# Expert weights split in eight chunks by two teams of engines, and attention's first operands loaded in the expert stage

## The diff under test

The weights are split in 8 chunks of 2 experts. ScalarE and VectorE do the first four as before, GpSimd does both parts of the last four, with the gathers of pairs 4 to 7 between them. TensorE waits, at each pair, for the chunk of that pair's expert. The mask copies of GpSimd come one for each four pairs in the gather loop, with one buffer in place of two. All loads for the first sequence's stacks, with their constant rows, are issued by SyncE in the expert stage, between the stores of y behind pair 7 and the rest. The constant rows are made in the stage of the shared expert. The diff, cut to its core:

```diff
+            nc.gpsimd.memset(keep["select"][:], 1.0).then_inc(select_made, 1)
+            nc.gpsimd.memset(keep["minus"][:], -1.0)
+            pool.wait_ge(select_made, 1)
+            nc.gpsimd.affine_select(out=keep["select"][:], in_=keep["select"][:], compare_op=ALU.is_equal, fill=0.0,
+                                    base=0, pattern=[[1, M], [0, sh.BS]], channel_multiplier=-1)
...
-    def gpsimd(self, pool):
+    def gpsimd(self, pool, b):
         nc, sh = self.nc, self.sh
-        pool.wait_ge(self.bias_ready, 1)
-        for b in range(sh.B):
-            if b >= 2:
-                pool.wait_ge(self.rows_stored[b % 2], 16 * (b // 2))
-            nc.gpsimd.tensor_copy(self.rows[b % 2][:],
-                                  self.bias[:, b, :].unsqueeze(2).broadcast_to([P, sh.M, sh.BS])).then_inc(self.rows_ready, 1)
-
-    def sync(self, sp):
-        for b in range(self.sh.B):
-            sp.wait_ge(self.rows_ready, b + 1)
-            sp.dma_start(self.dram["mask"][b], self.rows[b % 2][:].rearrange("p n c -> p (n c)")).then_inc(
-                self.rows_stored[b % 2], 16)
-
-    def sync_end(self, sp):
-        for i in range(2):
-            sp.wait_ge(self.rows_stored[i], 16 * (self.sh.B // 2))
+        if past(b, 1):
+            pool.wait_ge(self.rows_stored, 16 * b)
+        nc.gpsimd.tensor_copy(self.rows[:].unsqueeze(1), self.bias[:, bass.ds(b, 1), :].unsqueeze(3).broadcast_to(
+            [P, 1, sh.M, sh.BS])).then_inc(self.rows_ready, 1)
+
+    def sync(self, sp, b):
+        at, ready = (b, b + 1) if isinstance(b, int) else (sp.snap(b), sp.snap(b + 1))
+        sp.wait_ge(self.rows_ready, ready)
+        sp.dma_start(self.dram["mask"][bass.ds(at, 1)].rearrange("o p n -> (o p) n"),
+                     self.rows[:].rearrange("p n c -> p (n c)")).then_inc(self.rows_stored, 16)
...
-    WC = 4
+    WC = 2
+    HALF = E // WC // 2
...
-                    sp.wait_ge(w_low, c - 1)
+                    sp.wait_ge(w_done, c - 1)
...
+            def load_stack():
+                for g in range(KD):
+                    for r in range(2):
+                        q, k = (dram["qk"][s, 0, g].rearrange("x (d r j) n -> r x d (j n)", r=2, j=4)[r] for s in range(2))
+                        rows = lambda s, at, n: stack0[s][64 * r + at:64 * r + at + n, 4 * g:4 * g + 4, :].rearrange(
+                            "p j n -> p (j n)")
+                        sp.dma_start(rows(0, 0, sh.HD), q[0]).then_inc(stack_here, 16)
+                        sp.dma_start(rows(0, sh.HD, 2 * sh.HD), q).then_inc(stack_here, 16)
+                        sp.dma_start(rows(1, 0, 2 * sh.HD), k).then_inc(stack_here, 16)
+                        sp.dma_start(rows(1, 2 * sh.HD, sh.HD), k[0]).then_inc(stack_here, 16)
+                mask0, top0 = 3 * sh.HD, 3 * sh.HD + sh.M
+                for r in range(2):
+                    mask = dram["mask"][0].rearrange("(r m j) n -> r m j n", r=2, j=sh.H // 2)[r]
+                    sp.dma_start(stack0[1][64 * r + mask0:64 * r + top0, :, :], mask).then_inc(stack_here, 16)
+                    sp.dma_start(stack0[0][64 * r + mask0:64 * r + top0, :, :],
+                                 keep["select"][:].unsqueeze(1).broadcast_to([sh.M, sh.H // 2, sh.N])).then_inc(stack_here, 16)
+                    sp.dma_start(stack0[1][64 * r + top0:64 * r + top0 + 2, :, :],
+                                 keep["minus"][:].unsqueeze(1).broadcast_to([2, sh.H // 2, sh.N])).then_inc(stack_here, 16)
+
+            for p in range(2 * U):
+                step(p, p)
+            choice.sync(sp, 0)
+            sp.wait_ge(choice.rows_stored, 16)
+            sp.wait_ge(w_done, CHUNKS)
+            load_stack()
+            with sp.Fori(2, PAIRS // U - 1) as h:
+                for i in range(U):
+                    step(U * h + i, i)
+                choice.sync(sp, h - 1)
+            for p in range(PAIRS - U, PAIRS):
+                step(p, p)
+            sp.wait_ge(choice.rows_stored, 16 * sh.B)
+            sp.wait_ge(stack_here, 16 * (4 * KD * 2 + 6))
             for i in range(2):
                 sp.wait_ge(y_stored[i], 16 * (PAIRS // 2))
-            choice.sync_end(sp)
...
+            def split(c):
+                i, experts = c % 2, slice(c * WC, (c + 1) * WC)
+                pool.wait_ge(w_here[i], (2 * WC + 1) * 16 * (c // 2 + 1))
+                nc.gpsimd.tensor_copy(w_part[0][:, experts].rearrange("p e k f -> p (e k f)"),
+                                      w_in[i][:].rearrange("p e k g f -> p (e k g f)")).then_inc(w_late, 1)
+                nc.gpsimd.tensor_copy(wd_part[0][:, experts], wd_in[i][:]).then_inc(w_late, 1)
+                pool.wait_ge(w_late, 2 * (c - HALF) + 2)
+                pool.wait_ge(w_done, c)
+                nc.gpsimd.tensor_tensor(w_part[1][:, experts].rearrange("p e k f -> p (e k f)"),
+                                        w_in[i][:].rearrange("p e k g f -> p (e k g f)"),
+                                        f32(w_part[0][:, experts]).rearrange("p e k f -> p (e k f)"),
+                                        ALU.subtract)
+                nc.gpsimd.tensor_tensor(wd_part[1][:, experts], wd_in[i][:], f32(wd_part[0][:, experts]),
+                                        ALU.subtract).then_inc(w_done, 1)
+
             for p in range(U):
                 step(p, p)
-            choice.gpsimd(pool)
-            with pool.Fori(1, PAIRS // U) as h:
+            pool.wait_ge(choice.score_in_psum, 1)
+            split(HALF)
+            split(HALF + 1)
+            for p in range(U, U + 2):
+                step(p, p % U)
+            split(HALF + 2)
+            split(HALF + 3)
+            for p in range(U + 2, 2 * U):
+                step(p, p % U)
+            pool.wait_ge(choice.bias_ready, 1)
+            choice.gpsimd(pool, 0)
+            with pool.Fori(2, PAIRS // U - 1) as h:
                 for i in range(U):
                     step(U * h + i, i)
+                choice.gpsimd(pool, h - 1)
+            for p in range(PAIRS - U, PAIRS):
+                step(p, p % U)
 
         @block.scalar
         def _(act):
-            for c in range(CHUNKS):
+            for c in range(HALF):
...
         def _(dve):
             choice.vector_own(dve)
-            for c in range(CHUNKS):
-                if c == 2:
-                    choice.vector_pick(dve)
...
+            choice.vector_pick(dve)
...
+                pe.wait_ge(w_done, pe.snap(experts[1] // WC + 1, min_val=1, max_val=CHUNKS))
...
-                if p == 1:
-
-                    pe.wait_ge(w_low, CHUNKS)
...
-        stack = [[sb(f"stack{s}{i}", [P, PAIRS, N], F32R) for i in range(2)] for s in range(2)]
+        stack = [[keep["stack0"][s], sb(f"stack{s}1", [P, PAIRS, N], F32R)] for s in range(2)]
...
-            def load_consts(i):
-                for r in range(2):
-                    sp.dma_start(f32(stack[0][i][64 * r + MASK0:64 * r + TOP0, :, :]),
-                                 o_unit[0][0:M, :].unsqueeze(1).broadcast_to([M, PAIRS, N])).then_inc(const_rows[i], 16)
-                    sp.dma_start(f32(stack[1][i][64 * r + TOP0:64 * r + ROWS, :, :]),
-                                 o_unit[1][0:2, :].unsqueeze(1).broadcast_to([2, PAIRS, N])).then_inc(const_rows[i], 16)
-
-            load_stack(0, 0)
-            sp.wait_ge(consts, 3)
-            load_consts(0)
             load_v(0)
-            load_stack(0, 1)
             top_rows(0)
-            load_consts(1)
+            for r in range(2):
+                sp.dma_start(f32(stack[0][1][64 * r + MASK0:64 * r + TOP0, :, :]),
+                             keep["select"][:].unsqueeze(1).broadcast_to([M, PAIRS, N])).then_inc(const_rows, 16)
+                sp.dma_start(f32(stack[1][1][64 * r + TOP0:64 * r + ROWS, :, :]),
+                             keep["minus"][:].unsqueeze(1).broadcast_to([2, PAIRS, N])).then_inc(const_rows, 16)
             load_v(1)
...
-            nc.gpsimd.memset(o_unit[0][0:M, :], 1.0).then_inc(consts, 1)
-            nc.gpsimd.memset(o_unit[1][0:2, :], -1.0).then_inc(consts, 1)
             nc.gpsimd.memset(vx[:], 0.0).then_inc(staged, 1)
-            pool.wait_ge(consts, 2)
-            nc.gpsimd.affine_select(out=o_unit[0][0:M, :], in_=o_unit[0][0:M, :], compare_op=ALU.is_equal, fill=0.0,
-                                    base=0, pattern=[[1, M], [0, BS]], channel_multiplier=-1).then_inc(consts, 1)
...
-                    pe.wait_ge(stack_here[b % 2][q // 2], LOADS * (b // 2 + 1))
-                    if b < 2 and q == 0:
-                        pe.wait_ge(const_rows[b], 16 * 4)
+                    if b >= 1:
+                        pe.wait_ge(stack_here[b % 2][q // 2], LOADS * ((b + 1) // 2))
+                    if b == 1 and q == 0:
```

(30 more changed lines are left out.)

## The computation

```python
xn = layernorm(x)
# attention: 16 heads of 16 features; blocks of 64 tokens, 8 x 8 of them
c = einsum(block_mean(q), block_mean(k)) * SCALE        # 8 x 8 scores of blocks, per head
block_mask = (c >= max(c, axis=-1)) | eye(8)            # k_keep is max(1, round(0.4)) = 1
scores = where(repeat(block_mask, 64, 64), q @ k.T * SCALE, -inf)
attn = softmax(scores) @ v @ proj_w.T + proj_b
# feed-forward: 16 experts (256 -> 128 -> 256), the best two of each token, and one shared expert
shared = silu(xn @ Sg) * (xn @ Su) @ Sd
probs = softmax(xn @ Wr); topk_p, topk_i = top_k(probs, 2)
routed = sum over e of (silu(xn @ Wg[e]) * (xn @ Wu[e]) @ Wd[e]) * c[:, e]
out = x + attn + routed + shared
```

## Where the time went without the edit

| | before |
|---|---|
| median of 3 runs | 1674.94 us |
| the profiled execution's own time | 1677.51 us |
| its span in the profile | 1675.8 us |
| TensorE busy | 1397.4 us (83%) |
| VectorE busy | 1190.7 us (71%) |
| ScalarE busy | 848.7 us (51%) |
| GpSimd busy | 552.5 us (33%) |
| mean granted TensorE clock | 0.938 |
| first weight load of the expert stage issued | 487.33 us |
| gathers before the mask copies end | 502.0 us |
| last result store of the expert stage issued | 778.95 us |
| first load of attention issued | 781.18 us |

### One profiled run, no edit

How to read it: one execution, slowest core, us unless ns; L and a number is a source line. 1 busy time by engine, 2 the same in 40 slices (tenths; PEclk the granted TensorE clock), 3 DMA queues, 4 the chain that set the end, 5 groups by cost and what they waited for, 6 DMA issues and landing times.

```text
span 1675.8 us, 26277 instructions
## 1 busy us (share of the span) xinstructions
PE 1397.4 (83%) x8792; PEld 833.8 (50%) x8793; DVE 1190.7 (71%) x1655; ACT 848.7 (51%) x1199; POOL 552.5 (33%) x600
## 2 busy tenths in 40 slices
PE   5631999999983899984559999999999999999996
PEld 2211888888873888883213333333333333333333
DVE  5766777777754455552638888888888888888871
ACT  2211333333323555552237766776766676776764
POOL 2100222222223666662023333343333333333360
PEclk9975999999985999998579999999999999999998
DMA  5612555555465555557746556656555656555510
GB/s 171 194 37 72 176 176 176 188 182 184 172 223 189 152 163 163 164 153 125 112 82 121 113 114 132 128 110 135 115 114 123 131 110 131 119 119 114 113 52 26
DMA packets 137076, 225.18 MB, mean 134 GB/s; under 512 B 17496, under 2 KB 98520, under 8 KB 130328
## 3 DMA queue, kind: packets, MB, share of 16 engines
q1 hardware_dynamic: 123928, 188.29, 44.0%
q0 software_dynamic: 13056, 35.67, 8.6%
HBM read 132.01 MB, written 90.18 MB: 133 GB/s over the span
## 4 chain that ended last, share of the span: by engine, by line
PE 40%; ACT 6%; DMA 2%; DVE 2%; SPq 2%; issue 1%; another core or an unknown queue 0%; DVEq 0%; ACTq 0%
PE at_ps_pv L1566 14%; PE at_ring L1554 11%; PE at_ring L1541 9%; ACT at_pt L1417 5%; PE at_ps_w L469 3%; DVE at_top L1464 2%; PE at_ps_w L1584 1%; DMA at_stack<-at_top_part 1%; PE at_ps_w L1594 1%; DMA at_stack<-at_o_unit 1%; PE at_ps_w L1577 1%; SPq L1302 0%; SPq L1322 0%; SPq L1324 0%
## 5 line engine op out<-in xcount | busy, mean ns | idle before, releaser
L1464 DVE TENSOR_REDUCE at_top<-at_ring 128x2 f32<-128x1024 f32 x512 | 620.8, 1221 | 140.1 <-PE at_ring L1541 130.9
L1417 ACT ACTIVATE at_pt<-at_ring 128x1024 f32<-128x1024 f32 x512 | 509.0, 1025 | 259.6 <-PE at_ring L1554 244.9
L1554 PE MATMUL at_ring<-at_stack 58*128 58x512 f32 x1024 | 251.9, 497 | 41.9 <-DMA at_stack<-at_top_part 20.0
L1566 PE MATMUL at_ps_pv<-at_pt,at_vx 128*32 128x512 f32 x2048 | 276.5, 612 | 5.5 <-ACT at_pt L1417 2.0
L1541 PE MATMUL at_ring<-at_stack 56*128 56x512 f32 x1024 | 232.2, 451 | 55.1 <-DMA at_stack<-at_o_unit 26.3
L1554 PEld LDWEIGHTS at_ring<-at_stack 58*128 58x128 f32 x1024 | 96.2, 185 | 276.0 <-issue 124.0
L1375 POOL COPY at_vx<-at_v_raw 128x256 f32<-128x256 f32 x64 | 25.1, 395 | 515.5 <-PE at_ps_pv L1566 492.6
L1541 PEld LDWEIGHTS at_ring<-at_stack 56*128 56x128 f32 x1024 | 100.1, 191 | 153.0 <-ACT at_pt L1417 99.7
L1023 POOL DMA_INDIRECT ex_xg<-scratch_xn,ex_stage x144 | 139.4, 968 | 81.2 <-POOL ex_stage L1017 48.7
L1384 POOL DMA_INDIRECT at_yg<-scratch_y,at_stage x128 | 122.5, 957 | 39.8 <-issue 31.3
L469 PE MATMUL sh_ps_gu<-sh_xh,sh_w_part 128*128 128x512 f32 x256 | 85.1, 404 | 38.3 <-DVE sh_xl L664 38.3
(11 more groups left out here) (187 smaller groups left out, 2312.7 us busy)
## 6 DMA issues: line engine op xcount, KB each, us to landing
scratch_qk<-sh_qk_part SPq DMA_DIRECT2D x128, 256.0 KB, 2.4
at_stack<-scratch_qk SPq DMA_DIRECT2D x128, 256.0 KB
scratch_y<-ex_y SPq DMA_DIRECT2D x72, 256.0 KB
at_stack<-scratch_qk SPq DMA_DIRECT2D x128, 128.0 KB
x_in<-in_x SPq DMA_DIRECT2D x16, 512.0 KB, 4.7
scratch_xn<-xn SPq DMA_DIRECT2D x16, 512.0 KB, 3.2
sh_part<-in_x SPq DMA_DIRECT2D x16, 512.0 KB, 4.3
scratch_v<-sh_v_out SPq DMA_DIRECT2D x16, 512.0 KB, 3.4
```

Of the source, the lines that this page charges most:

```text
L1417: nc.scalar.activation(pt[t][:, pi], ring[place["st", k] % RING][:], ACT.Exp, scale=float(HD) ** -0.5).then_inc(exp_ready, 1)
L1464: v.tensor_reduce(top[u % 2][:].rearrange("p (r c) -> p r c", r=2)[:, :, 4 * pi + t], ring[place["s", k] % RING][:], AX, ALU.max).then_inc ...
L1554: last = nc.tensor.matmul(ring[place["st", k] % RING][:, r, :], stack[1][b % 2][rows, 2 * q + pi, t * P:(t + 1) * P], stack[0][b % 2][rows ...
L1566: last = nc.tensor.matmul(ps_pv[32 * i:32 * i + 32, :], vx[:, t, 4 * (u % Q) + i, :], pt[t][:, i % 2, i // 2, :], start=(t == 0), stop=(t ...
```

## On the chip

Change in run time: +5.9%.

The changed kernel takes 1776.57 us (1773.66 to 1779.55, 8 runs) where the kernel before took 1676.64 us (1674.39 to 1680.84, 8 runs): ratio 1.0594, 95% interval 1.058 to 1.0608. It is 100 us slower, and 1666 us was forecast.

What follows compares the result with a forecast made beforehand. The prediction took GpSimd's gathers to set the pace of the expert loop. Its terms, -22 us for attention's loads, +6 us for GpSimd's work and +7 us for the burst, gave -9 us: 1666 us, range 1651 to 1680.

Steps and rivals of the forecast that it cites:

- the sum: Whole kernel: -22 us at attention's start, +6 us of GpSimd work and +7 us from the load burst, -9 us.
- The step that failed: Expert loop: 16 mask copies moved among the gathers were to cost 12.5 us, without waiting for stores.
- That the gathers set the pace: Expert loop: gathers issued by GpSimd set the pace, 3.24 us for each pair of tiles.
- The splits on GpSimd: Expert stage: four weight splits at 5.8 us each, 23 us; with the mask copies 36 us for 29.5, +6 us.
- Attention's early loads: Start of attention: of 22.9 us from first load to TensorE's start, nearly 22 us were to go.
- The burst of loads in the loop: Expert loop: stack loads of some 25 us ahead of the y stores, 6 to 8 us of it reaching the gathers.
- the strongest way to a slower kernel: Expert loop: the burst blocks y stores and slows gathers throughout, GpSimd losing 25 us instead of 7, giving 1684 us.
- The chance of slower: Whole kernel: chance 0.18 that the change makes it slower, beside 0.68 faster and 0.14 same.

## Afterwards

### Why the prediction was wrong

**The main cause was put at nothing in the sum.** 1666 us was forecast and 1776.57 measured. The change took away one of two mask buffers, put the mask copies between the groups of gathers on GpSimd, and put the mask's store behind the y stores in SyncE's program. That closes a circle: gathers, wait for the copy, which waits for a mask store, which waits for a y, which TensorE gives three pairs late. The pipeline runs dry in each of 15 groups: 124.7 us of waits on GpSimd, 14 of them 6 to 7 us long and one of 29.7 us, in an expert stage that got 125.3 us longer. Moving the one line that stores the mask ahead of the y stores took the kernel from 1776.57 to 1681.75 us; giving the copies a second buffer, with every store left in place, did the same (1.0037 times the kernel before, where the moved line gave 1.004). Taking only the burst of stack loads out of the loop left it at 1782.25 us, with all 15 waits.

**The step that failed** is the prediction's sentence that the mask copies "move among the gathers and still cost 16 x 0.78 = 12.5 us, now without waiting for stores". The copy's own time was well bounded: 0.61 us each, 9.7 us for 16. The wait was dismissed as if the store began when its copy ended: it lands 2.4 us after it is issued, and some 13 us lie between two copies. But it is issued only after what stands before it in SyncE's program, and there stood y stores, whose data TensorE makes three pairs later than it transposes their rows. Both could be read from the code.

**That the gathers set the pace** held. A delay of the gathers went to the end of the stage almost whole: 124.7 us of waits, 125.3 us of stage. The Trainium skill, "Perfetto Trace Analysis", section "Optimization Strategy", says of such a picture that "the same gap repeating for a stretch of the kernel on the engine that should be saturated" can mean too few buffers. By that page, the trace agrees: on TensorE a gap of some 6.6 us repeats every 20.3 us, and a second mask buffer removed the waits behind it.

**The splits on GpSimd** were put at 5.8 us each and took 5.2 us (511.39 to 516.62 us). With the mask copies out of its way GpSimd came to the ninth pair 9.0 us earlier than before (545.70 against 554.73), and the 15 copies in the loop give back 9 us. This term is nearly nil where +6 us was forecast, in part because two waits that the sum left out nearly cancel. Before, the copies kept GpSimd from the gathers not for 29.5 us but for 12.3 + 27.6 = 39.9: beside the 17.2 us of waits for stores that were counted, it waited 10.2 us for VectorE's choice of the blocks. After, it waits 9.6 us for weights before its first split. Taking the splits off GpSimd moved nothing (1688.3 against 1688.29 us, both with the mask store ahead of the y stores and the stack loads at the end of the stage), but in that kernel other waits took their place (16.2 us for TensorE to free a gather buffer, and 11.8 in place of 6.35 us for the first mask store), so what the splits cost alone stays open.

**Attention's early loads** were right in kind and size: attention got 23.7 us shorter where 22 was forecast, and TensorE starts at once.

**The burst of loads in the loop** was put at 7 us, and at 25 us in the case named as the strongest way to a slower kernel. It costs 24.3 us: with the mask store first, the last product of the stage came at 808.4 us with the loads in the loop and at 784.1 us with the loads at the end. The slack of two y buffers and four gather buffers was overrated: the next mask store behind the burst kept GpSimd waiting 21.9 us, and rows gathered during the burst reached TensorE 9.4 us after their gather was issued, where it was 1.9 us outside the burst. The kernel with the mask store first is therefore still 0.4% slower than the kernel before. By the spans, its last product of the expert stage starts 30.9 us later (808.4 against 777.5 us: 24.3 us by the burst, and 6.6 us that are there with the loads last as well, where one wait of 6.35 us for the first mask store remains), attention's first product follows that 22.9 us sooner (3.7 against 26.6 us), and attention itself takes 2.5 us less: 1681.3 against 1675.8 us.

**The clock** fell as a consequence, and can account for a small part of the loss only. In the window 640 to 760 us TensorE was granted 0.83 of full speed in the changed kernel, and 1.00 with the mask store moved, with the same work for each pair. Behind an idle gap of 6.5 us it was granted 0.50, the level of 1.2 GHz, from 654 to 656 us, and 1.00, 2.4 GHz, again from 658 us; the first transposes of a group took 1.11 us in place of 0.60, and its first step 4.9 us (653.33 to 658.25) in place of 2.8. That step stands inside the circle. As an estimate, the third pair's rows were there by 657.87 + 1.9 = 659.8 us (1.9 us from the end of a gather's issue, 671.54, to its transposes, 673.45), and TensorE came to them at 661.04: the lower clock lengthened a turn by about 1.2 of its 6.7 us of waiting. No run isolates this.

The chance of slower was put at 0.18, and the way to it that was named, the burst, is real, but its price of 24 us is far from the 125 us. What it would have taken is to follow each wait of the moved copy backwards: to its semaphore, to the store that raises it, and to everything that stands before that store in the program of the engine that issues it.

### What to carry to other kernels

When an operation moves into the loop that sets the pace, its wait moves too: write down which transfer ends the wait, what stands before that transfer in its issuer's program, and how late the producers of those are. A buffer taken away may be worth nothing or everything; it was worth 95 us here because the freed slot came back only after the pipeline's full depth. A store that is ready early belongs ahead of stores that come late, and a large preload in the middle of a loop holds up every store issued behind it, so count its whole length against the loop before counting what it hides.

### What was not expected of the hardware

What a burst of loads does to the transfers behind and beside it. With the mask store issued ahead of the y stores, one mask store stands right behind the 22 loads in SyncE's queue (first fence), and the copy that waits for it starts at 602.25 us (second):

```profile
578.45 0.40 SPq L924 DMA_DIRECT2D scratch_mask<-ex_mask_rows  x1
```

```profile
602.25 0.61 POOL L918 COPY ex_mask_rows<-ex_block_bias 128x512 f32 x1 [21.86 <-DMA scratch_mask<-ex_mask_rows]
```

So this store took about 24 us, where a mask store of the changed kernel outside the burst landed in 2.4 us (665.36 to 667.78). The Trainium skill, "DMA: Bandwidth & Descriptors", section "Queues, rings and completion order", says that each DMA engine takes the descriptors of a ring in order; by that, this trace agrees, as a store of 256 KB waited for loads of 3.65 MB, the sum of the 22 sizes in the trace. Order in one queue isn't the whole of it. The gathers, which GpSimd issues in another queue than SyncE's, were late as well. One pair's gather was issued by 570.7 us, and TensorE had its rows at 580.12, 9.4 us later, where it was 1.9 us outside the burst (671.54 to 673.45 in the changed kernel):

```profile
580.12 1.11 PE L1194 MATMUL ex_ps_x<-ident,ex_xg 128*128 128x128 f32 x4 [13.66 <-DMA ex_xg<-scratch_xn,ex_stage]
```

The DMA engines' busy share was 0.98 from 566 to 590 us, and 0.57 from 610 to 650. How much of the 24 us is order and how much is full DMA engines isn't separated here.

On GpSimd rounding showed no cost in these shapes: its copies of 128 x 512 elements took 0.61 us whether they spread the mask in float32 or wrote the rounded type, and its subtraction of 128 x 1024 into that type took 2.37 us, as one of its float32 operations of that shape did before (the mean of 32).
